# Split 127-row transfers, earlier feed-forward weights, a second Y bank in slot 0, and feed-forward steps moved beside the exponential

## The diff under test

- The last 127 rows of a sequence, in loads to xq and xr and in stores, are moved as 112 and 15 rows. The store of the last chunk's single row moves from SyncE's queue to ScalarE's.
- The loads of w_up and w_down are issued before the first window. PT is written to memory in two halves, each as soon as it is there.
- In slot 0 the second Y block goes to the other Y bank, and doesn't wait for the eviction of the first.
- The v0 and bos matmuls take 32 columns of weights at a time and not 64.
- On VectorE, in slots 28 to 31, steps of the feed-forward work stand between the subtraction of the maximum and the sum.

```diff
@@ -263,7 +263,7 @@
 
         def row_parts(n):
 
-            return 3 if n % 4 == 3 else 1
+            return 4 if n % 4 == 3 else 1
 
         def rows_done(n):
 
@@ -311,6 +311,9 @@
 
         def c_bank(s, q):
             return bank[(0, 2)[q] if s == 30 else C_BANK[q]]
+
+        def y_bank(s, b):
+            return Y_BANK[b if s == 0 else 0]
 
         def squared(n):
             return gT[0] if n < 4 else gT[2] if n % 2 else gsq
@@ -354,7 +357,8 @@
                 if b == 0:
                     wk_load(1)
                 sp.dma_start(xq[:, t0 + TPI:t0 + 7, :], x[b, 1 + ITER_TOK:897, :].rearrange("(m p) c -> p m c", p=P)).then_inc(s_xq[2 * b + 1], 16)
-                sp.dma_start(xq[0:127, t0 + 7, :], x[b, 897:1024, :]).then_inc(s_xq[2 * b + 1], 16)
+                sp.dma_start(xq[0:112, t0 + 7, :], x[b, 897:1009, :]).then_inc(s_xq[2 * b + 1], 16)
+                sp.dma_start(xq[112:127, t0 + 7, :], x[b, 1009:1024, :]).then_inc(s_xq[2 * b + 1], 16)
 
             x_load(0)
             sp.dma_start(wo_sb[:, :, :], w_out.rearrange("(t p) n -> p t n", p=P)).then_inc(s_wout, 16)
@@ -384,19 +388,21 @@
                         sp.dma_start(raw[row:row + SEG + 1:SEG, :, :],
                                      x[b, 0, :].unsqueeze(0).unsqueeze(1).broadcast_to([2, CPAIR, P])).then_inc(s_raw, 16)
 
+            for i in range(2):
+                sp.dma_start(w_ff[:, i, :].rearrange("p (t d) -> p t d", t=FT) if i == 0 else w_ff[:, 1, :],
+                             w_up.rearrange("(t p) d -> p t d", p=P) if i == 0 else w_down).then_inc(s_wff, 16)
             sp.wait_ge(s_zero, 1)
             sp.wait_ge(s_raw0, 1)
             window(0, 0)
             x_load(1)
-            for i in range(2):
-                sp.dma_start(w_ff[:, i, :].rearrange("p (t d) -> p t d", t=FT) if i == 0 else w_ff[:, 1, :],
-                             w_up.rearrange("(t p) d -> p t d", p=P) if i == 0 else w_down).then_inc(s_wff, 16)
             sp.dma_start(wth8[:, :], w_th.unsqueeze(1).broadcast_to([H, IL, H])).then_inc(s_small, 16)
             sp.dma_start(b_sb[:, :], b_out.rearrange("(c o) -> c o", o=1)).then_inc(s_small, 16)
-            sp.wait_ge(s_eva, read_no("A", "p", 2))
-            sp.wait_ge(s_evd, read_no("D", "p", 3))
-            sp.dma_start(pt_rows.rearrange("g o c -> o g c"), PT[:, :, :]).then_inc(s_pt, 16)
-            sp.wait_ge(s_pt, 16)
+            for half in range(2):
+                sp.wait_ge(s_eva, read_no("A", "p", 2 * half))
+                sp.wait_ge(s_evd, read_no("D", "p", 2 * half + 1))
+                hs = slice(8 * half, 8 * half + 8)
+                sp.dma_start(pt_rows[hs].rearrange("g o c -> o g c"), PT[:, hs, :]).then_inc(s_pt, 16)
+            sp.wait_ge(s_pt, 32)
             sp.dma_start(R[:, :, :], pt_rows.rearrange("g (a b) c -> (g a) b c", a=IL)).then_inc(s_R, 16)
             flat = out.rearrange("b n c -> (b n) c")
 
@@ -410,7 +416,8 @@
                     sp.dma_start(xr[n == 7][:, :, :], x[b, t0:t0 + CHUNK, :].rearrange("(m p) c -> p m c", p=P)).then_inc(s_xr[n == 7], 16)
                 else:
                     sp.dma_start(xr[n == 7][:, 0, :], x[b, t0:t0 + P, :]).then_inc(s_xr[n == 7], 16)
-                    sp.dma_start(xr[n == 7][0:P - 1, 1, :], x[b, t0 + P:N, :]).then_inc(s_xr[n == 7], 16)
+                    sp.dma_start(xr[n == 7][0:112, 1, :], x[b, t0 + P:t0 + P + 112, :]).then_inc(s_xr[n == 7], 16)
+                    sp.dma_start(xr[n == 7][112:P - 1, 1, :], x[b, t0 + P + 112:N, :]).then_inc(s_xr[n == 7], 16)
                     sp.dma_start(xr[n == 7][P - 1:P, 1, :], x[b, 0:1, :]).then_inc(s_xr[n == 7], 16)
 
             def store(n):
@@ -421,7 +428,8 @@
                     sp.dma_start(flat[t0:t0 + CHUNK, :].rearrange("(m p) c -> p m c", p=P), y2[own(n)][:, :, :]).then_inc(f_store[own(n)], 16)
                 else:
                     sp.dma_start(flat[t0:t0 + P, :], y2[own(n)][:, 0, :]).then_inc(f_store[own(n)], 16)
-                    sp.dma_start(flat[t0 + P:r0 + N, :], y2[own(n)][0:P - 1, 1, :]).then_inc(f_store[own(n)], 16)
+                    sp.dma_start(flat[t0 + P:t0 + P + 112, :], y2[own(n)][0:112, 1, :]).then_inc(f_store[own(n)], 16)
+                    sp.dma_start(flat[t0 + P + 112:r0 + N, :], y2[own(n)][112:P - 1, 1, :]).then_inc(f_store[own(n)], 16)
                     sp.dma_start(flat[r0:r0 + 1, :], y2[own(n)][P - 1:P, 1, :]).then_inc(f_store[own(n)], 16)
 
             def next_window(c):
@@ -442,8 +450,6 @@
             n = CHUNKS - 1
             sp.wait_ge(f_out7, 1)
             sp.dma_start(flat[B * N - CHUNK + 1:B * N - P + 1, :], y2[own(n)][:, 0, :]).then_inc(f_store[own(n)], 16)
-            sp.wait_ge(f_out7, 2)
-            sp.dma_start(flat[B * N - N:B * N - N + 1, :], y2[own(n)][P - 1:P, 1, :]).then_inc(f_store[own(n)], 16)
             for n in range(CHUNKS - 4, CHUNKS):
                 sp.wait_ge(f_store[own(n)], stored(n))
 
@@ -623,7 +629,7 @@
                     part = 8 + 2 * s + b
                     act.wait_ge(s_Y, part + 1)
                     copy(Y_out(b, part // 8 % 2, 2 * (part % 8)),
-                         bank[Y_BANK[0]][:, :].rearrange("p (h t i) -> p h t i", h=2, i=IL)).then_inc(s_Ye, 1)
+                         bank[y_bank(s, b)][:, :].rearrange("p (h t i) -> p h t i", h=2, i=IL)).then_inc(s_Ye, 1)
 
             def stage(n):
 
@@ -687,7 +693,7 @@
 
             for s in range(STEPS):
                 if s == LAG + 1:
-                    act.wait_ge(s_pt, 16)
+                    act.wait_ge(s_pt, 32)
                 if s == FIRST[0] - 1:
                     act.wait_ge(s_small, 32)
                 if s > LAG:
@@ -770,7 +776,10 @@
             result(6)
             act.wait_ge(f_out7, 2)
             flat = out.rearrange("b n c -> (b n) c")
-            act.dma_start(flat[B * N - P + 1:B * N, :], y2[own(7)][0:P - 1, 1, :]).then_inc(f_store[own(7)], 16)
+            t0 = B * N - P + 1
+            act.dma_start(flat[t0:t0 + 112, :], y2[own(7)][0:112, 1, :]).then_inc(f_store[own(7)], 16)
+            act.dma_start(flat[t0 + 112:B * N, :], y2[own(7)][112:P - 1, 1, :]).then_inc(f_store[own(7)], 16)
+            act.dma_start(flat[B * N - N:B * N - N + 1, :], y2[own(7)][P - 1:P, 1, :]).then_inc(f_store[own(7)], 16)
 
         @block.vector
         def _(dve):
@@ -984,19 +993,31 @@
                     if k == 2:
                         x1_lo(n)
                 if s == LAG + 1:
-                    dve.wait_ge(s_pt, 16)
+                    dve.wait_ge(s_pt, 32)
                 if s > LAG:
                     ct_lo(s - LAG - 1)
                 if s >= LAG:
                     at_lo(s - LAG)
+                for n, k in ffn(s):
+                    if k == 5 and n == 3:
+                        hidden_sum(n)
                 for n, k in ffn(s):
                     if k == 1:
                         input_scale(n)
                         up_input(n)
                 shift(s)
                 for n, k in ffn(s):
-                    if k == 5:
+                    if k == 5 and n < 3:
                         hidden_sum(n)
+                    if k == 5 and n == 3:
+                        second_sum(n)
+                    if k == 6 and n == 3:
+                        second_norm(n)
+                    if k == 0 and n == 5:
+                        residual(n)
+                if s == STEPS - 1:
+                    input_scale(5)
+                    up_input(5)
                 if s < 2:
                     absolute_sum(s)
                 if s == 2:
@@ -1023,16 +1044,14 @@
                 if s == 6:
                     fills(IN_STEP[6][-1:])
                 for n, k in ffn(s):
-                    if k == 0:
+                    if k == 0 and n < 5:
                         residual(n)
-                    if k == 6:
+                    if k == 6 and n < 3:
                         second_norm(n)
 
             at_lo(30)
             ct_lo(29)
-            input_scale(5)
             at_lo(31)
-            up_input(5)
             ct_lo(30)
             ct_lo(31)
             x1_lo(5)
@@ -1094,7 +1113,7 @@
                         even = bnk
                         continue
                     if kind == "x":
-                        pe.wait_ge(s_xq[i], 48 if i % 2 else 16)
+                        pe.wait_ge(s_xq[i], 64 if i % 2 else 16)
                         for k in range(4):
                             ins = nc.tensor.transpose(bnk[:, P * k:P * k + P], xq[:, 4 * i + k, :], ident[:, :])
                     elif kind == "w":
@@ -1142,15 +1161,15 @@
                     elif kind == "v0":
                         pe.wait_ge(s_x0T, 16 * B)
                         for k in range(8):
-                            for lo in (0, 64):
+                            for lo in range(0, P, 32):
                                 c = P * k + lo
-                                ins = mm(bnk[lo:lo + 64, 2 * k:2 * k + 2], w_sb[2][:, c:c + 64], x0T[:, :],
```

(9 more changed lines are left out.)

## The computation

```python
x = layernorm(x + attn(x)); x = layernorm(x + ffn(x))

# attn: q, k, v = split(x @ w_qkv); q *= 64 ** -0.5
sim  = einsum('bhnid,bhnjd->bhnij', qw, kw)       # windows of 16 queries
attn = softmax(where(mask, -max, sim))
attn = einsum('gh,bhnij->bgnij', w_th, attn)      # talking heads
out  = einsum('bhnij,bhnjd->bhnid', attn, vw)
out  = concatenate([out_bos, out]); return (out @ w_out + b_out)[:, :n]

# ffn: h = gelu(ternary(x, w_up)); return ternary(h, w_down)
# ternary(x, w): alpha = mean(abs(w)); w_t = sign(w) * (abs(w) > 0.5 * alpha)
#                return x / (rms(x) + 1e-8) @ w_t.T
```

## The kernel as it stood

| what | value |
|---|---|
| time, median of 3 runs | 251.7 us (251.66 to 251.91) |
| the profiled execution's own time | 252.29 us |
| its span | 250.5 us |
| mean granted TensorE clock | 0.974 of full speed |
| busy: TensorE / VectorE / ScalarE / GpSimd | 228.0 / 176.0 / 162.9 / 92.8 us |
| chain that ended last: TensorE / VectorE / ScalarE / DMA | 53% / 19% / 18% / 2% |

### Its profile

How to read it: one execution, slowest core, us unless ns; L and a number is a source line. 1 busy time by engine, 2 the same in 40 slices (tenths; PEclk the granted TensorE clock), 3 DMA queues, 4 the chain that set the end, 5 groups by cost and what they waited for, 6 DMA issues and landing times.

```text
span 250.5 us, 9873 instructions
## 1 busy us (share of the span) xinstructions
PE 228.0 (91%) x4279; PEld 203.9 (81%) x4279; DVE 176.0 (70%) x461; ACT 162.9 (65%) x311; POOL 92.8 (37%) x111
## 2 busy tenths in 40 slices
PE   7798999999999999999999999999999878999930
PEld 6697989988899998889988788888888757889820
DVE  0643589988677883688467875678567988885870
ACT  2584466777666558974797559755977344988660
POOL 7044114531343351635435251525452622121550
PEclk9999799999999999999999999999999999999975
DMA  6637570020010002000201020010101001000011
GB/s 213 214 90 198 169 199 5 3 65 3 3 55 13 24 3 59 10 25 5 63 4 33 14 64 5 0 47 25 41 3 47 0 3 40 9 1 21 5 44 42
DMA packets 18911, 11.69 MB, mean 47 GB/s; under 512 B 2036, under 2 KB 17972, under 8 KB 18740
## 3 DMA queue, kind: packets, MB, share of 16 engines
q1 hardware_dynamic: 18016, 9.94, 14.0%
q10 hardware_dynamic: 852, 1.12, 1.3%
HBM read 8.91 MB, written 2.10 MB: 44 GB/s over the span
## 4 chain that ended last, share of the span: by engine, by line
PE 53%; DVE 19%; ACT 18%; issue 3%; DMA 2%; POOL 1%; POOLq 0%; SPq 0%; DVEq 0%; ACTq 0%
PE bank L1078 9%; PE bank L1080 8%; PE bank L1079 8%; PE bank L1227 6%; PE bank L1201 6%; DVE CTl L856 5%; ACT CTh L561 3%; PE bank L1185 3%; DVE AT L861 3%; ACT L653 3%; DVE E L870 2%; DMA xq<-in_L_attn_x 2%; ACT Yb L561 2%; ACT gT L653 2%; ACT E L705 2%
## 5 line engine op out<-in xcount | busy, mean ns | idle before, releaser
L856 DVE TENSOR_TENSOR CTl<-bank,CTh 128x512 fp32r<-128x512 f32 x64 | 41.0, 682 | 24.6 <-ACT CTh L561 24.4
L503 POOL TENSOR_TENSOR E<-E,rc 128x400 f32<-128x400 f32 x32 | 27.9, 871 | 81.6 <-DVE rc L878 81.5
L561 ACT ACTIVATE Yb<-bank 128x512 f32<-128x512 f32 x64 | 38.4, 600 | 28.4 <-PE bank L1080 28.0
L1078 PE MATMUL bank<-xTh,Gh 128*128 128x256 f32 x128 | 40.3, 315 | 3.0 <-ACT Yb L561 2.1
L705 ACT ACTIVATE E<-E 128x400 f32<-128x400 f32 x32 | 17.3, 540 | 37.2 <-DVE E L870 37.0
L1078 PE MATMUL bank<-CTh,Mh 128*128 128x256 f32 x128 | 37.0, 289 | 1.9 <-DVE CTl L856 1.9
L1079 PE MATMUL bank<-xTl,Gh 128*128 128x256 f32 x128 | 36.2, 282 | 0.0
L1080 PE MATMUL bank<-CTh,Ml 128*128 128x256 f32 x128 | 36.1, 282 | 0.0
L1080 PE MATMUL bank<-xTh,Gl 128*128 128x256 f32 x128 | 36.0, 281 | 0.0
L1079 PE MATMUL bank<-CTl,Mh 128*128 128x256 f32 x128 | 36.0, 281 | 0.0
L561 ACT ACTIVATE CTh<-bank 128x512 fp32r<-128x512 f32 x64 | 34.7, 599 | 1.9 <-PE bank L1227 1.8
(11 more groups left out here) (142 smaller groups left out, 465.7 us busy)
## 6 DMA issues: line engine op xcount, KB each, us to landing
raw<-in_L_attn_x SPq DMA_DIRECT2D x37, 64.0 KB
pt_rows<-PT SPq DMA_DIRECT2D x1, 1024.0 KB, 6.2
R<-pt_rows SPq DMA_DIRECT2D x1, 1024.0 KB, 6.9
xr<-in_L_attn_x SPq DMA_DIRECT2D x6, 128.0 KB
out<-y SPq DMA_DIRECT2D x6, 128.0 KB, 1.9
raw<-in_L_attn_x SPq DMA_DIRECT2D x12, 56.0 KB
w_sb<-in_L_attn_w_qkv ACTq DMA_DIRECT2D x2, 256.0 KB, 4.7
w_sb<-in_L_attn_w_qkv SPq DMA_DIRECT2D x2, 256.0 KB, 4.9
```

What stands on the lines that cost most here:

```text
L503: tt(e, e, rc[s % 2][:, :].unsqueeze(2).broadcast_to([P, TILES, WIN]), ALU.mult).then_inc(s_norm, 1)
L561: copy = lambda o, i, **k: nc.scalar.activation(o, i, ACT.Copy, **k)
L856: v.tensor_tensor(ct_view(CTl[s // 4 % 2], s % 4, q), c_view(s, q), ct_view(f32(CTh[s // 4 % 2][:, :, :]), s % 4, q), ALU.subtract).then_i ...
L1078: mm(o, wh, rh, start=start, stop=False, **k)
```

## A guess before measuring

It took TensorE's pace in slots 0 and 1, VectorE's waits in slots 28 to 31 and a one-engine last store as bounds: 1.7, 1.6 and 1.9 us, together 5.2 off 251.7, so 246.5 us, range 244.6 to 248.8.

## Measured

The edit saved 2.7% of the run time.

The kernel after takes 245.1 us (median of 4 runs, 244.96 to 245.47), against 251.8 us (251.66 to 252.21) for the kernel before in the same comparison: a ratio of 0.9734, 95% interval 0.9717 to 0.9751, so 6.7 us less. Its profiled execution took 244.96 us, with a span of 243.2 us and a mean granted clock of 0.984. That of before took 252.29 us with a span of 250.5 us, so the two profiles differ by 7.3 us, a little more than the medians do. In all ratios an execution more than 1.5% slower than the fastest of its kernel is left out, since some executions take longer whatever the kernel.

The account below looks back on a forecast made before the run.

Parts of the forecast that it names:

- the start: Slots 0 and 1, where TensorE sets the pace: second Y bank, narrower matmuls and a fuller clock, together 1.7 us.
- the middle: Slots between start and end, where TensorE and VectorE alternate: the earlier gain must pass through for 246.5 us.
- the last store: End of the kernel: 127 rows split into 112 and 15 shrink a 3.2 us tail; 1.9 us gained in sum.
- VectorE's gaps: Slots 28 to 31: work moved into three idle gaps beside the exponential gives 0.5 to 0.6 us each, sum 1.6 us.
- the two issues: End: two more store issues follow each other on ScalarE's queue, costing near 0.3 us each.
- the landing: End: the last store still takes near 2 us to land.
- the moving: End: moving the 127 rows, 3.2 us at 22 GB/s, shrinks to under half a microsecond as 112 and 15 rows.
- the wait for the Y bank: Slot 0: second Y block waits for the first's eviction; the second bank takes away about 0.6 us.
- the v0 and the bos matmuls: First slots: as 32-column pieces running side by side, each group should lose about 0.3 us.
- the clock: Half-clock stretch until about 29 us costs about 1.6 us; even chance a fuller stretch ahead removes part, some 0.5 us.
- The early weights: Start: earlier ternary weights take a wait off VectorE, but nothing off the path.

## Review

### Why the prediction was right, and which terms were mis-sized

The forecast was 246.5 us, by 5.2 us less in three places; measured were 245.1 us, 6.7 us less (ratio 0.9734, interval 0.9717 to 0.9751). Direction and places were right, and the time lay in the range. The gain of the start also passed through the middle, as the forecast needed: from slot 2 to slot 28 it was 160.46 us, and 160.41 before. The sum came out too small because two terms, the last store and VectorE's gaps, were read too low. The third, the start, came out near by luck: two of its errors cancel.

**The main cause.** Idle time on the path went, at the start, in the last slots and at the end. Experiments that put one part back into the kernel after, or did it alone in the kernel before, size the parts by the stretch of the trace that they change: 2.94 us (last store), 2.50 us (VectorE's order in slots 28 to 31) and 1.46 us (second Y bank 0.95, 32 columns 0.52): 6.9 us, against 6.7 us measured. An agreement that close is partly luck, since the executions of one kernel in this comparison differ by up to 0.55 us. No engine does less work to speak of: TensorE is busy 227.4 us after and 228.0 us before.

**The last store: forecast 1.9 us, measured 2.94.** The forecast had one transfer of 127 rows as a tail of 3.2 us at 22 GB/s that shrinks to under half a microsecond as 112 and 15 rows, less two more issues. The mechanism was right. One transfer of 127 rows moves at a steady 22 GB/s, where the other stores reach 200 to 300, and the mean busy share of the 16 DMA engines is 0.07 from 247 to 249 us of the kernel before, about one of sixteen. With the 127 rows alone put back into the kernel after, the tail at 22 GB/s was there again, the stretch from VectorE's last scaling to the end was 6.38 us and not 3.22, and the kernel took 247.8 us. With them alone split in the kernel before, and the single row on ScalarE's queue, the stretch went from 6.16 to 3.21 us. The Trainium skill says why, on its page DMA: Bandwidth & Descriptors (section on why a DMA increments its semaphore by 16 and not by 1): a transfer is dealt to the largest number of engines, at most 16, that divides its outer size on both sides, so 127 rows go to one; by that rule, 112 go to 16 and 15 to 15. The trace agrees: the tail at 22 GB/s is gone with 112 and 15. What was mis-sized is the time behind the first issue. From its start to the end of the span it was 5.53 us in the kernel before (244.97 to 250.5), so 1.9 us less left 3.6 us; measured were 2.6 us (240.61 to 243.2). Of these, 0.9 us lie between the starts of the first and the third issue, and 1.7 us between the start of the third and the end. The forecast had about 0.6 us for the two issues, near 2 us for the landing and up to half a microsecond for the moving. But the moving needs no term of its own: the bytes of the first two stores move while the later issues go on, and the last bytes had moved near 242.3 us, half a microsecond after the third issue ended at 241.78 us.

**VectorE in slots 28 to 31: forecast 1.6 us, measured 2.50.** The forecast was that work moved into three of the gaps in which VectorE waits for the exponential gives back 0.5 to 0.6 us each, and that in slot 31 it outlasts the gap. The mechanism was right here as well: with the old order put back, the waits of 2.4 us for the exponential returned, and from slot 28 to slot 31 it was 16.58 us and not 14.07. The forecast took the gain of a gap to be its idle time. But what counts is the work that leaves its old place, less what it delays in the new one. In slot 28 the next step that stayed started 1.08 us after the reciprocal and starts 0.12 us after it now, and in the gap the moved steps delay the sum by only 0.09 us. They start 0.49 us after a subtraction that is shown as 0.57 us long, and the sum starts 0.07 us before the last of them ends, so the gap, listed as 0.54 us idle, holds more than that. The three slots gave 0.92, 0.82 and 0.76 us. One small step, the sum of squares of the hidden values (hss), went ahead of the subtraction and not behind it, and slot 27 is 0.08 us longer (7.69 against 7.61 us), most likely for it, so some 2.4 us are left. In slot 31 the moved work did outlast the gap: the sum comes 0.3 us later than it would have (1.48 us after the subtraction and not 1.18). Nothing is lost by it, since VectorE's next wait, for an AT that ScalarE writes behind a table load of 1.28 us, ends 5.14 us after the subtraction, and 5.15 us in the kernel before.

**The start: forecast 1.7 us; the change itself gives 1.46.** The forecast gave 0.6 us to the wait for the Y bank, 0.3 us each to the v0 and the bos matmuls, and 0.5 us to the clock. The second bank gives 0.95 us and not 0.6: with the second bank alone taken out of the kernel after, TensorE's gap came back and the slots came that much later. The 0.6 us is near what TensorE's busy time shows (0.45 us of the microsecond from 23 us); in the waits of the kernel before, from 22 to 30 us, the weight loads stood 0.9 us for the eviction of Yb, and that row was the nearer one:

```profile
PEld bank L1078 <- ACT Yb L561: 0.9, 1, 0.9
```

The narrower v0 and bos matmuls give 0.52 us in place of the 0.6 forecast; v0 went from 1.10 to 0.71 us. So 0.35 us too little for the bank and half a microsecond for a clock that the change doesn't mend nearly cancel. The early weights took no time off the path, as forecast: VectorE's wait of 2.5 us for them is gone, but with one bank and 64 columns put back, the kernel after takes 10.29 us from slot 0 to slot 2, as the kernel before does at full clock.

**The clock: the step that failed.** The forecast saw the granted clock at 0.50 from 25 to 29 us behind the wait for the Y bank and counted half a microsecond for a fuller TensorE that might keep it up. That stretch did cost 1.47 us in its own execution (11.76 against 10.29 us from slot 0 to slot 2), but the wait doesn't bring it each time. With the start of the kernel before and only the last store split, the wait was there (TensorE busy 0.31 us of the microsecond from 23 us) and the clock stayed at 1.00; with the old bank, with 64 columns, and with both put back it stayed at 1.00 too. Taking 1.47 us for a gain of the change would be wrong; whether the change makes such a fall rarer is not shown, as each kernel has one profile. The tail of the kernel after shows the other side of it: from 232 to 234 us its clock is at 0.51, where the same work 5.1 us later in the kernel before had 1.00.

The kernel after, then the kernel before, then the kernel after with the 127 rows alone put back, which has the same code up to the last store, in windows of 2 us:

```profile
232.00:234.00 2.00, 2.00 (x15) 2.00 (x9) 1.80 (x8) 1.97 (x4) 1.23 (x2) 0.51 0.00 0
```

```profile
237.00:239.00 2.00, 1.32 (x9) 0.91 (x8) 1.93 (x8) 1.97 (x4) 1.50 (x2) 1.00 0.00 0
```

```profile
232.00:234.00 2.00, 1.67 (x15) 1.25 (x15) 1.72 (x8) 1.97 (x5) 1.15 (x2) 1.00 0.00 0
```

The path from slot 31 to the last scaling took 33.50 us in the kernel after and 32.72 us in the kernel before, so 0.78 us went back: 5.1 us of lead at slot 31 were 4.4 us at the last scaling. The same code with the clock at 1.00, with the 127 rows alone put back, took 32.89 us, so the fall of the clock is the likely reason for some 0.6 us of it. In the experiments, all with the clock at 1.00 until TensorE's work ends, this stretch took anything from 32.75 to 33.16 us, with old and new order alike; that spread stays open. The Trainium skill, page TensorE: Matmul & The Clock Gate (section What's actually happening), says that the activity window by which the clock is set runs freely and doesn't start anew with the kernel. The runs here fit that: one start, the clock at 0.50 in one execution and at 1.00 in another. Whether the fall in the tail comes from where the kernel's work falls against such a window was not tested.

So the two profiles differ by 7.3 us and not 6.9: 1.47 us of a clock fall that only the profile of before has, less 0.78 us in the tail of after, less 0.3 us before slot 0 and in the middle, most of which lies in the time up to slot 0, which differs by as much between executions of one code.

### What to carry to other kernels

A last store that isn't spread shows as a steady, low GB/s over many slices up to the end; that is time on the path in full, and cutting the row count into a part that divides well and a small rest gives most of it back (here 2.94 us of a tail of 3.2 us). On an engine that sets the pace, work moved beside a wait is worth what leaves its old place less what it delays in the new one, and that can be more than the idle time of the wait. A stretch at half clock in one profile is a fact of one execution: before it is counted as a cost of the code or as a gain of a change, look at the same stretch in a second profile.

### What the runs showed of the hardware that was not expected

- The granted clock behind the same work of TensorE, with the same 0.7 us idle in it, was 0.50 for some 3.4 us in one execution and 1.00 in another, worth 1.47 us in slots where TensorE sets the pace. In slots where VectorE sets it, a fall cost nothing: with the last store split in the kernel before, the clock was at 0.53 to 0.61 from 205 to 209 us, and from slot 28 to slot 31 it was 16.58 us there against 16.57 us with the clock at 1.00.
- Of three stores issued one after the other on one queue (0.37, 0.47 and 0.27 us), the last bytes had moved half a microsecond after the last issue ended, and the program ended 1.7 us after the start of that issue. A store of 128 KB shows 1.8 us from issue to landing in the same stretch. So each earlier store cost its issue alone, 0.4 to 0.5 us, and only the last one the time to landing.
- The v0 matmuls took 1.10 us as 32 of 64 columns and 0.71 us as 64 of 32 columns: 34 and 11 ns each, so twice the instructions in two thirds of the time. On the path this was worth less: 0.28 us in the slot of v0.
